# Gathered rows of two graph convolutions: one queue for the row-by-row transfers in place of two

### What does this kernel compute?

```python
def gcn_conv(x, edge_index, W, b):
    ...
    norm = deg_inv_sqrt[row] * deg_inv_sqrt[col]
    h = x @ W
    msg = h[row] * norm[:, None]
    out = jax.ops.segment_sum(msg, col, num_segments=n)
    return out + b
...
h = gcn_conv(x, edge_index, W1, b1)
h = gcn_conv(h, edge_index, W2, b2)
```

### Which lines change?

The number of "r" groups falls from 6 to 4, and SyncE issues all four tiles of each: 16 tiles per convolution in place of 12, and ScalarE issues none, in place of 12. The eight tiles that are left go to two more "f" groups (187 in place of 185), fetched by GpSimd. The "r" groups stand after every 44th fetched group in place of every 29th.

```diff
-            XG, RG = 17, 6
+            XG, RG = 17, 4
...
-            CHUNKS = RG * (G // 2) * P // LOAD
+            CHUNKS = RG * G * P // LOAD
...
-                order += [("r", j) for j in range(RG) if (j + 1) * 29 == g]
+                order += [("r", j) for j in range(RG) if (j + 1) * 44 == g]
...
-                def rows_one_by_one(q, half, c):
-
-                    u, p0 = half + c // (P // LOAD) % (G // 2), c % (P // LOAD) * LOAD
-                    j = c // (P // LOAD) // (G // 2)
+                def rows_one_by_one(q, c):
+
+                    u, p0 = c // (P // LOAD) % G, c % (P // LOAD) * LOAD
+                    j = c // (P // LOAD) // G
...
-                                rows_one_by_one(sp, 0, c)
+                                rows_one_by_one(sp, c)
...
-                        ae.wait_ge(s_line, 16)
-                        done = 0
                         for g in range(NF):
                             if g - 1 in whole:
                                 take(whole.index(g - 1))
                             if g - 4 in whole:
                                 take_turned(whole.index(g - 4))
-                            for c in range(done, min(CHUNKS, chunk_at(g + 1))):
-                                rows_one_by_one(ae, G // 2, c)
-                            done = min(CHUNKS, chunk_at(g + 1))
```

### What does the profiler show before the change?

The page is one execution under the profiler, slowest core; times in us unless marked ns, Lnnn a source line. Parts: engine busy times, 40 slices in busy tenths (PEclk is TensorE's granted clock), DMA queues, the critical chain, the costliest instruction groups (busy, mean ns, idle before and its releaser), DMA issues. The chain is left out here.

```text
span 6230.9 us, 115932 instructions
## 1 busy us (share of the span) xinstructions
PE 4494.4 (72%) x26878; PEld 3707.6 (60%) x27040; DVE 3870.3 (62%) x13515; ACT 2371.1 (38%) x5196; POOL 4089.6 (66%) x4201
## 2 busy tenths in 40 slices
PE   4555566547777776666589888768888857888886
PEld 2555555437777776666545555545454556778786
DVE  4777777755555555888556555455555546666665
ACT  3555655344444444777400000010000045666662
POOL 1777777427777776444377777567777737777773
PEclk8777777656666666888699999889999965555556
DMA  5555555215555555555122222122222223333332
GB/s 154 157 159 158 161 162 158 69 42 155 157 154 155 156 154 151 163 170 166 43 61 62 61 60 61 49 59 62 61 61 62 57 48 58 59 58 59 58 59 49
DMA packets 751489, 624.10 MB, mean 100 GB/s; under 512 B 350006, under 2 KB 645002, under 8 KB 750858
## 3 DMA queue, kind: packets, MB, share of 16 engines
q0 software_dynamic: 153856, 344.32, 21.1%
q1 hardware_dynamic: 590860, 271.51, 16.3%
q10 hardware_dynamic: 6144, 1.59, 0.1%
HBM read 532.42 MB, written 84.51 MB: 99 GB/s over the span
## 5 line engine op out<-in xcount | busy, mean ns | idle before, releaser
L1213 POOL DMA_INDIRECT sum_rows<-tab_row,src_idx x1480 | 1432.3, 968 | 605.3 <-issue 449.1
L1261 PE MATMUL sum_pX<-sum_mask,sum_part 128*128 128x512 bf16 x4836 | 1131.7, 382 | 9.2 <-issue 0.9
L627 POOL DMA_INDIRECT l_rows<-tab_qv,src_idx x832 | 791.4, 951 | 367.7 <-issue 246.2
L627 POOL DMA_INDIRECT l_rows<-tab_wh,src_idx x832 | 788.0, 947 | 347.2 <-issue 249.1
L362 POOL DMA_INDIRECT l_rows<-tab_ax,src_idx x832 | 790.0, 950 | 291.7 <-issue 266.6
L1362 DVE TENSOR_TENSOR acc<-acc,sum_pA 128x128 f32 x1664 | 475.4, 286 | 786.4 <-PE sum_pA L1293 660.8
L1261 PEld LDWEIGHTS sum_pX<-sum_mask,sum_part 128*128 128x128 bf16 x4998 | 493.4, 99 | 525.0 <-issue 16.1
L677 PE MATMUL l_pA<-l_hotA,l_wrow 128*128 128x128 f32 x3328 | 715.8, 385 | 56.5 <-DVE acc L863 54.9
L649 PE MATMUL l_pK<-l_winr,l_hotT 128*128 128x128 f32 (+1 forms) x3328 | 666.3, 339 | 68.5 <-DVE l_logit L771 44.0
L677 PEld LDWEIGHTS l_pA<-l_hotA,l_wrow 128*128 128x128 f32 x3328 | 648.4, 289 | 67.3 <-ACT l_hotA L724 33.6
L649 PEld LDWEIGHTS l_pK<-l_winr,l_hotT 128*128 128x128 f32 x3328 | 637.1, 284 | 79.1 <-issue 51.2
(11 more groups left out here) (276 smaller groups left out, 7690.1 us busy)
## 6 DMA issues: line engine op xcount, KB each, us to landing
l_winr<-tab_k SPq DMA_DIRECT2D x832, 64.0 KB
spill<-l_rows SPq DMA_DIRECT2D x104, 512.0 KB
sum_rows<-spill SPq DMA_DIRECT2D x104, 512.0 KB
sum_rows_r<-tab_row SPq DMA_DIRECT2D x3072, 0.5 KB
sum_rows_r<-tab_row ACTq DMA_DIRECT2D x3072, 0.5 KB
l_winr<-tab_b SPq DMA_DIRECT2D x840, 32.0 KB
sum_line<-src_lo SPq DMA_DIRECT2D x104, 256.0 KB
sum_rows<-tab_row,src_idx POOLq DMA_INDIRECT x1480
```

The costliest lines, as they stand in the source:

```text
L627: nc.gpsimd.indirect_dma_start(rows[:, g % R, u, :], None, table, bass.IndirectOffsetOnAxis(src_idx[:, t:t + 1], 0)).then_inc(s_rows[g % R ...
L1213: nc.gpsimd.indirect_dma_start(rows[:, g % R, u, :], None, tab_row, bass.IndirectOffsetOnAxis(src_idx[:, t:t + 1], 0)).then_inc(s_rows[g % ...
L1261: last = nc.tensor.matmul(pX[:, k % 2, :], part[:, i, h, :], mask[:, step % MASKS, :], start=h == 0 and i == 0, stop=h == NB - 1 and i == 2)
```

### How fast was the old version?

| | before |
|---|---|
| median of 3 runs | 6206.21 us |
| the profiled execution | 6233.07 us |
| its span | 6230.9 us |
| PE busy | 4494.4 us (72%) |
| DVE busy | 3870.3 us (62%) |
| ACT busy | 2371.1 us (38%) |
| POOL busy | 4089.6 us (66%) |
| mean granted TensorE clock | 0.754 |
| row-by-row transfers, SPq | 3072 |
| row-by-row transfers, ACTq | 3072 |

### What did the forecast say?

SyncE's row issue was taken to bound each convolution: chunks and line loads end near 4103 us, 20 us of tail gives 4123 us, 114 us more, twice 228 us, for 6435 us in a range of 6380 to 6510 us.

### What happened to the run time?

Run time went up by 5.0%.

The changed kernel takes 6530.79 us, the median of 9 runs (6503.05 to 6536.66), beside 6209.47 us of the kernel before in the same rounds (10 runs). The ratio is 1.0501, with a 95% interval of 1.048 to 1.0521. It is slower by 5%, some 320 us, and lies above the forecast range of 6380 to 6510 us.

A forecast was written before the change was run, and what follows sets the result against it.

The forecast's parts named there:

- SyncE becomes the pace in place of GpSimd: In each convolution, SyncE's 128 chunks were to end later than GpSimd's gathers: 114 us more, twice, 228 us.
- SyncE alone is a little quicker, 7.5 us a chunk: With ScalarE issuing no rows, SyncE's chunk of 16 rows was estimated at 7.5 us, against 7.7 to 7.8 us traced.
- 982 us had been summed: Per convolution, SyncE's 126 chunks after the first code wait were put at 945 us, plus 37 us for line-load pairs.
- The hint for 7.5 us: Before the change, 32 of ScalarE's row transfers took 13.48 us, read as 6.7 us a chunk on a shared queue.
- the rival outcome of 6220 us: SyncE takes 6.7 us a chunk or less, GpSimd stays the pace; near 6220 us; within 0.3% 0.04, faster 0.02.
- 20 us behind the last chunk: At each convolution's end, ten fetched groups follow the last row group, GpSimd's buffers holding eight: an estimated 20 us.
- 4005 + 4 us: Before the change, the first convolution's last gather was issued at 4005 us and its group summed some 4 us later.
- The line loads run late with the rows, and GpSimd's ring of buffers can't absorb it: Line loads between SyncE's chunks delay the picks, which GpSimd's ring can't absorb; no separate size given.
- Eight more gathers cost 10 us per convolution: GpSimd fetches 187 groups in place of 185: eight gathers more, 10 us per convolution if nothing else gives.
- ScalarE's freed time is off the path: ScalarE, no longer issuing rows, was to gain nothing for the kernel from its freed time; no size given.

### Why was the prediction wrong in size, and right in cause?

The main cause is that SyncE, which now issues the rows of sixteen tiles alone, is slower at it than GpSimd is at gathering the rest: 128 chunks of 16 rows, at 7.8 to 8.0 us each. A convolution went from 947.3 to 1107.0 us, and TensorE waited 237.7 us for row groups in the first one, 30.3 us before. With half of the rows issued by ScalarE again and all else as changed, the kernel took 6240.1 us in place of 6530.8 us (6222.3 us before the change in those rounds).

- **"SyncE becomes the pace in place of GpSimd": right.** SyncE's waits for VectorE's codes fell from 192.3 us to 71.3 us in the two convolutions, and GpSimd's waits for buffers rose from 1.8 to 289.0 us. With 12 tiles on SyncE in place of 16 the kernel took 6265.6 us and TensorE waited for no row. With constant row addresses, which bring the same 16 tiles at 4.8 us a chunk, it took 6242.0 us.
- **"SyncE alone is a little quicker, 7.5 us a chunk": this step failed.** The traffic of ScalarE's queue had not slowed it: 160 transfers took 78.29 us with ScalarE issuing beside and 78.09 us with ScalarE's queue silent. The 126 chunks after the first wait, with the pairs of line loads between them, took 1017.8 us, where 982 us had been summed; less 2.3 us for each of the 15 pairs that is 7.8 us a chunk and not 7.5 us. The 7.7 to 7.8 us that the trace before the change showed would have given 1007 to 1020 us. That is 36 us per convolution. The hint for 7.5 us was a misreading: ScalarE's 6.7 us a chunk came from a stretch of only two chunks, with one register load (1.3 us on ScalarE) between them, and was compared with SyncE's stretch of ten chunks, with nine loads. Like for like, ten chunks took ScalarE 74.57 us and SyncE 78.29 us. The same assumption, driven further, was the rival outcome of 6220 us, in which SyncE keeps up with GpSimd.
- **"20 us behind the last chunk": too small.** It was 32.3 us. Twelve groups still had to be summed in a row, each with four additions (1.54 us) and a mask for the one-hot matrix (0.68 us) on VectorE, and the first few still shared TensorE with picks. That is 12 us per convolution, and 48 us with the term above. Against it stands a smaller miss: the last addition before the change ended at 4011.85 us and not at 4005 + 4 us, which had made the loss 3 us too large. So 45 to 46 us per convolution were missing (159.7 us measured, 114 us forecast), some 91 us in all. They bring the forecast of 6435 us to 6526 us, and the kernel before ran 3 us slower in these rounds than at the time of the forecast; 6530.8 us were measured.
- **"The line loads run late with the rows, and GpSimd's ring of buffers can't absorb it": it happens, and isn't the main cost.** VectorE waited 60.3 us for lines in the first convolution. With the line loads moved to ScalarE's queue that wait was gone, but the kernel still took 6425.4 us: a convolution became 52 us shorter, for the most part the 35.5 us for which SyncE had waited for the first code, and some 0.9 us for each pair of line loads. The 2048 rows alone still took it 1018.5 us. So rows, not lines, ended last.
- **"Eight more gathers cost 10 us per convolution": in keeping with the runs, and hidden now.** They show when the queue is fast enough: of the loss 18 us in all remained with half of the rows on ScalarE again, and 20 us with constant row addresses on SyncE, where two convolutions with eight more gathers each should cost 20 us.
- **"ScalarE's freed time is off the path": right.** ScalarE was busy for 2371.1 us before and 2372.2 us after; issuing isn't in that number. Giving ScalarE half of the rows back cost the kernel nothing that shows; it took 291 us less.

The Trainium skill, page "DMA: Bandwidth & Descriptors", section "Issuing engines are not separate DMA queues", says that transfers of all issuing engines run on the same 16 DMA engines, and that issuing from several saves only the sequencer's time to start them, "usually small relative to the DMA itself". No run here tests the first half. In this kernel the sequencer's time was not small: SyncE spent 0.49 us on each row, TensorE could start 1.1 us after the last row was issued, and issuing from two engines again saved 291 us of the kernel (6530.8 to 6240.1 us).

### What carries over to other kernels?

Before work is moved from two issuing queues to one, count the issuing engine's whole time per transfer from long stretches of the timeline in which it never stops (here 0.49 to 0.50 us for a row with its address in a register), and compare it with the stage, not with the engine's busy time, which leaves issuing out. Compare the rates of two queues only over stretches of equal length: what is done once a chunk is left out at the stretch's start, and that made two chunks look like 6.7 us each where ten took 7.5 us each. Don't discount a queue's measured rate because a neighbour falls silent, unless two stretches of the trace, with and without the neighbour, differ. When transfers are this small, look at what the issuer does between them: fixed addresses made them 1.6 times as fast.

### What did the runs show of the hardware that was not expected?

- A plain DMA of 512 bytes with its row number in a register cost SyncE 0.49 us and 0.30 us with a constant (102.26 and 62.11 us for 208), though the DMA instruction itself is not longer: its median is 227 ns in the first and 252 ns in the second. The difference lies between the DMA instructions: two short ones for the address of each row, and a register load of 1.23 us for every 16 rows.
- ScalarE is a little quicker at it than SyncE: 160 such rows took it 74.57 us and SyncE 78.29 us at about the same time, 0.47 and 0.49 us each. The register loads are not the reason, as ScalarE's took 1.30 us by the median and SyncE's 1.23 us; a chunk's first to last transfer took 6.0 us on ScalarE and 6.5 us on SyncE. No run tells why.
- The two queues did not slow each other where it could be seen: SyncE's 160 rows took 78.29 us beside ScalarE's and 78.09 us alone.
- TensorE's matmuls on row groups took 421 ns by the median in the changed kernel, and 275 ns with three row groups, where it never waited for them. (Before the change the median was 421 ns too; TensorE waited there at 9 of the 12 row groups.) The eight right behind the wait of 65.24 us took 2.05 us, the next group's eight, 6 us later, 1.05 us. The granted clock was 0.84 over a convolution of the changed kernel, where TensorE sat idle for rows, and 0.93 before. A part of the longer tail may come from it, which wasn't separated.
